# Expert token lists from one-hot products in SBUF, in place of scatters to DRAM

**Trace summary.** The page is one execution under the profiler, slowest core; times in us unless marked ns, Lnnn a source line. Parts: engine busy times, 40 slices in busy tenths (PEclk is TensorE's granted clock), DMA queues, the critical chain, the costliest instruction groups (busy, mean ns, idle before and its releaser), DMA issues.

```text
span 904.6 us, 23908 instructions
## 1 busy us (share of the span) xinstructions
PE 752.8 (83%) x7329; PEld 648.7 (72%) x7330; DVE 468.0 (52%) x1308; ACT 473.9 (52%) x1183; POOL 426.3 (47%) x384
## 2 busy tenths in 40 slices
PE   5799997879797984305688888899999999999994
PEld 4588885768686874203567777778888888888883
DVE  4758785878686786341144543453333333333331
ACT  4677874768585775032354454544444444444441
POOL 2012254656464755744356555554444444444422
PEclk9999998999899998557799999999999999999998
DMA  8202030303031111300433233222333333333322
GB/s 300 79 8 95 19 106 8 105 6 105 9 102 52 35 51 34 71 0 13 135 89 64 54 92 93 37 39 47 47 47 47 49 49 47 47 49 50 47 30 24
DMA packets 58305, 53.85 MB, mean 60 GB/s; under 512 B 29664, under 2 KB 52832, under 8 KB 56096
## 3 DMA queue, kind: packets, MB, share of 16 engines
q0 software_dynamic: 19072, 20.60, 14.0%
q1 hardware_dynamic: 38480, 27.58, 11.1%
q10 hardware_dynamic: 720, 5.24, 1.7%
HBM read 38.85 MB, written 14.55 MB: 59 GB/s over the span
## 4 chain that ended last, share of the span: by engine, by line
PE 59%; DMA 10%; issue 8%; DVE 8%; POOL 7%; ACT 3%; another core or an unknown queue 1%; SPq 1%; DVEq 1%; POOLq 0%; ACTq 0%
PE bank L451 17%; PE bank L452 17%; PE bank L453 17%; POOL lists L1364 5%; DMA lists<-entry,slot_of 4%; DMA out<-y_rows,add_ids 4%; PE bank L497 3%; PE bank L467 2%; PE bank L491 2%; DVE rows L1008 1%; PE bank L483 1%; ACT pt L782 1%; DMA add_ids<-lists 1%; DVE y_rows L1305 1%
## 5 line engine op out<-in xcount | busy, mean ns | idle before, releaser
L1290 DVE TENSOR_TENSOR pt<-probs 128x512 f16<-128x512 f32 x156 | 131.9, 848 | 268.8 <-ACT probs L916 268.8
L1461 POOL DMA_INDIRECT out<-y_rows,add_ids x78 | 125.1, 1604 | 209.7 <-DVE y_rows L1305 195.4
L915 ACT ACTIVATE probs<-bank 128x512 f16<-128x512 f32 x156 | 93.2, 597 | 226.0 <-PE bank L453 219.1
L451 PE MATMUL bank<-e_w,probs 128*128 x624 | 171.0, 274 | 20.6 <-DVE y_rows L1305 20.6
L451 PE MATMUL bank<-v_hi,e_w 128*128 128x256 f16 x624 | 172.7, 277 | 8.2 <-issue 5.0
L452 PE MATMUL bank<-v_lo,e_w 128*128 128x256 f16 x624 | 172.6, 277 | 0.0
L453 PE MATMUL bank<-v_hi,e_w 128*128 128x256 f16 x624 | 172.5, 276 | 0.0
L452 PE MATMUL bank<-e_w,probs 128*128 x624 | 170.9, 274 | 0.0
L453 PE MATMUL bank<-e_w,pt 128*128 x624 | 170.6, 273 | 0.0
L1364 POOL DMA_INDIRECT lists<-entry,slot_of x128 | 130.0, 1016 | 46.5 <-issue 40.3
L773 ACT ACTIVATE probs<-probs,low 128x128 f32<-128x128 f32 x256 | 99.2, 392 | 10.8 <-DVE low L975 10.8
(11 more groups left out here) (163 smaller groups left out, 1648.2 us busy)
## 6 DMA issues: line engine op xcount, KB each, us to landing
stage<-in_expert_w SPq DMA_DIRECT2D x11, 1024.0 KB
stage<-in_expert_w ACTq DMA_DIRECT2D x5, 1024.0 KB
e_w<-in_attn_w SPq DMA_DIRECT2D x3, 768.0 KB, 8.3
x_in<-in_x SPq DMA_DIRECT2D x8, 256.0 KB, 4.5
ctxt<-in_ctx_t SPq DMA_DIRECT2D x8, 256.0 KB, 2.7
x_res<-in_x SPq DMA_DIRECT2D x8, 256.0 KB
out<-x SPq DMA_DIRECT2D x8, 256.0 KB
normed<-rows SPq DMA_DIRECT2D x8, 256.0 KB
```

The lines of the kernel that those rows point to most:

```text
L451: pe.matmul(dst, left_hi, right_hi, start=first, stop=False, skip_group_check=check)
L915: act.activation(act_hi[:, q, :, :], flat, ACT.Gelu_apprx_tanh, scale=1.0 / W_SCALE).then_inc(gelu_hi_done, 1)
L1290: dve.tensor_tensor(act_lo[:, q, :, :], act_f[:, q % 2, :, :], act_hi[:, q, :, :], ALU.subtract).then_inc(act_ready, 1)
L1461: pool.indirect_dma_start(out=out_flat, out_offset=bass.IndirectOffsetOnAxis(ap=add_ids[:, sub, 0:1], axis=0), in_=y_out[:, sub, :], in_of ...
```

**Old kernel.**

| | before |
|---|---|
| median of 3 runs | 914.92 us (910.73 to 915.2) |
| the profiled execution's own time | 906.35 us |
| its span | 904.6 us |
| mean granted TensorE clock | 0.941 |
| busy: TensorE / VectorE / ScalarE / GpSimd | 83% / 52% / 52% / 47% |
| weight load of 128x128 float16 (L451 PEld) | 98 ns |
| chain that ended last: TensorE / DMA / issue / VectorE / GpSimd | 59% / 10% / 8% / 8% / 7% |

**Task.**

```python
x = x + xattn(layernorm(x), ctx, ctx, mask, WQ, WK, WV, WO)      # 16 batches x 128 tokens, 16 heads of 64
x = x + ffn(layernorm(x), router_w, up_w, down_w)

def ffn(x, router_w, up_w, down_w):                               # 8 experts, hidden 1024, top 4
    weights = softmax(einsum('bsd,de->bse', x, router_w))
    topk_weights, topk_indices = top_k(weights, 4)
    topk_weights = topk_weights / sum(topk_weights)
    h = gelu(einsum('bsd,edh->bseh', x, up_w))
    y = einsum('bseh,ehd->bsed', h, down_w)
    return sum(topk_weights[..., None] * take_along_axis(y, topk_indices), axis=2)
```

**Patch.** The scatters and `lists` are gone. For each pair and each of its 16 columns (batch, expert) a slot is split into a row (0 to 127) and a block of 128. `find_rows` makes a one-hot of the row, 128x128, and a one-hot of the block multiplied by the token id and by the gate in two float16 parts; 16 matmuls of 128x128 by 128x48 place ids and gates, and VectorE adds the two results to `collected` in SBUF. For pairs 0 to 5 `find_rows` runs on GpSimd, for pairs 6 and 7 on VectorE. After the last pair the lists are transposed, put in the order of the tiles by a product with a one-hot, and copied to `tile_id` and `tile_gate`, from which the gathers, the gates and the adds of all 39 tiles take their columns; the loads of ids for each tile are gone, and GpSimd's loop over tiles is unrolled. `EARLY` goes from 10 to 8: matrices 8 and 9 are split during the expert stage, as 10 to 15 are. The split of matrix 7 (`mat_low`) goes from VectorE to GpSimd. One gelu of two columns is put ahead of the expert stage.

```diff
@@ -42,12 +42,14 @@
 STEPS = PAIRS * HG
 TOK = 2 * SEQ
 TOKENS = BATCH * SEQ
+BLOCKS = TOKENS // P
+GATE_SCALE = 2048.0
 LIST_TILES = TOKENS // TOK
 ALL_TILES = EXPERTS * LIST_TILES
 TILES = (TOPK * TOKENS + EXPERTS * (TOK - 1)) // TOK
 MAT = 2048
 MATS = 2 * EXPERTS
...
@@ -323,6 +354,29 @@
         def apart(engine):
 
             engine.nop(nofuse=True)
+
+        def find_rows(engine, pair):
+
+            engine.wait_ge(routing, ROUTE_STEPS * pair + ROUTE_SLOTS)
+            apart(engine)
+            engine.tensor_copy(slot_float[:, :, :], slot_parts[:, :, :, :].rearrange("p k b e -> p k (b e)")).then_inc(row_ready, 1)
+            engine.wait_ge(row_ready, pair + 1)
+            apart(engine)
+            blocks = [P, 2 * EXPERTS, BLOCKS]
+            engine.tensor_tensor(block_gap[:, :, :], bcast(slot_start[:, :].unsqueeze(2), blocks),
+                                 bcast(block_start[:, :].unsqueeze(1), blocks), ALU.subtract).then_inc(gap_ready, 1)
+            for n in range(2 * EXPERTS):
+                found = engine.tensor_scalar(in_row[:, n, :], row_number[:, :], slot_row[:, n:n + 1], None, ALU.is_equal)
+            found.then_inc(in_row_ready, 1)
+            engine.wait_ge(gap_ready, pair + 1)
+            apart(engine)
+            engine.tensor_scalar(in_block[:, :, :], block_gap[:, :, :], 0.0, None, ALU.is_equal).then_inc(block_found, 1)
+            engine.wait_ge(block_found, pair + 1)
+            apart(engine)
+            full = [P, 2 * EXPERTS, 3, BLOCKS]
+            engine.tensor_tensor(spread[:, :, :, :], bcast(in_block[:, :, :].unsqueeze(2), full),
+                                 bcast(values[:, :, :, :].rearrange("p v b e -> p (b e) v").unsqueeze(3), full),
+                                 ALU.mult).then_inc(spread_ready, 1)
 
 
...
-            tile(0)
-            tile(1)
-            with sp.Fori(2, TILES - 2) as t:
-                tile(t)
-            for t in range(TILES - 2, TILES + 1):
-                tile(t)
             sp.wait_ge(add_done, 32 * TILES)
             sp.wait_ge(x2_stored, 16 * PAIRS)
 
...
+            def lists(i, g, kind, half_of):
+
+                dst = open_t(i, g, kind)
+                pair = PAIRS - 1 if kind in ("last0", "last1") else i - 2
+                pe.wait_ge(spread_ready, pair + 1)
+                pe.wait_ge(in_row_ready, pair + 1)
+                for b in range(2):
+                    for k in range(EXPERTS // 2):
+                        n = b * EXPERTS + half_of * (EXPERTS // 2) + k
+                        last = pe.matmul(dst[:, k * 3 * BLOCKS:(k + 1) * 3 * BLOCKS], in_row[:, n, :],
+                                         spread[:, n, :, :].rearrange("p v a -> p (v a)"),
+                                         start=b == 0 and k == 0, stop=b == 1, skip_group_check=True)
+                last.then_inc(t_full, 1)
+
             def slot(i, g):
 
...
                 if "ranks" in bank_uses(i, g):
                     ranks(i, g)
+                if "last0" in bank_uses(i, g):
+                    lists(i, g, "last0", 0)
+                    lists(i, g, "last1", 1)
 
             pe.wait_ge(ident_ready, 1)
             pe.wait_ge(xn_done, 2)
...
+            pe.wait_ge(split_done, 2)
+            for k, source in enumerate((list_id, list_gate)):
+                for side in range(2):
+                    n = 2 * k + side
+                    last = pe.transpose(sort_bank[0:ALL_TILES, n * P:(n + 1) * P],
+                                        source[:, :].rearrange("p (n a) -> p a n", a=2)[:, side, :], ident[:, :])
+            last.then_inc(sort_mm, 1)
...
+            pe.wait_ge(lists_copied, 1)
+            pe.wait_ge(table_math, SORT_STEP)
+            for n in range(4):
+                last = pe.matmul(sorted_bank[:, n * ALL_TILES:(n + 1) * ALL_TILES], list_t[:, n, :], one_hot_f[:, :],
+                                 start=True, stop=True)
+            last.then_inc(sort_mm, 1)
             pe.matmul(table_bank[0:1, 0:ALL_TILES], tile_col16[:, :], one_hot[:, :],
...
                 for g in range(HG):
                     slot(i, g)
-            for n in range(PAIRS, EARLY):
-                mat_scale(n)
-                mat_high(n)
+            act.activation(gelu_first[:, :], half[:, :], ACT.Gelu_apprx_tanh)
 
...
@@ -1071,25 +1118,42 @@
                 if number == 11:
                     step = dve.reciprocal(inv_mass[:, :], mass[:, :])
                 if number == 12:
+                    step = dve.scalar_tensor_tensor(out=gate[:, :, :], in0=chosen[:, :, :], scalar=GATE_SCALE,
+                                                    in1=wide(inv_mass[:, :], full, 2), op0=ALU.mult, op1=ALU.mult)
+
+                if number == 13:
                     if not isinstance(pair, int) or pair >= 1:
-                        dve.wait_ge(scattered, 16 * 2 * EXPERTS * pair)
-                    step = dve.tensor_tensor(entry[:, :, :, 1].bitcast(F32), chosen[:, :, :],
-                                             wide(inv_mass[:, :], full, 2), ALU.mult)
-
-                if number == 13:
+                        dve.wait_ge(spread_ready, pair)
+                    step = dve.tensor_copy(values[:, 1, :, :], gate[:, :, :])
+                if number == 14:
+                    step = dve.tensor_tensor(values[:, 2, :, :], gate[:, :, :], values[:, 1, :, :], ALU.subtract)
+
+                if number == 15:
                     dve.wait_ge(ids_next, pair + 1)
                     step = dve.scalar_tensor_tensor(out=place[:, :, :], in0=picked[:, :, :], scalar=0.0,
                                                     in1=wide(from_end[:, :], full, 2),
                                                     op0=ALU.is_equal, op1=ALU.mult)
-                if number == 14:
-                    step = dve.tensor_tensor(place[:, :, :], place[:, :, :], list_base[:, :, :], ALU.add)
-                if number == 15:
+                if number == 16:
                     dve.wait_ge(t_full, t_use(i, g, "ranks") + 1)
                     dve.tensor_tensor(slot_of[:, :, :], trans_bank[t_bank(i, g, "ranks")][:, 0:2 * EXPERTS]
                                       .rearrange("p (b e) -> p b e", b=2), place[:, :, :], ALU.add).then_inc(t_lo_done, 1)
-                if number in (15, 16):
-                    step = dve.tensor_tensor(picked_sum[:, :], picked_sum[:, :], picked[:, number - 15, :], ALU.add)
+                    dve.wait_ge(t_lo_done, t_use(i, g, "ranks") + 1)
+                    if not isinstance(pair, int) or pair >= 1:
+                        dve.wait_ge(in_row_ready, pair)
+                        apart(dve)
+                    step = dve.tensor_scalar(slot_low[:, :, :], slot_of[:, :, :], P - 1, None, ALU.bitwise_and)
+                if number == 17:
+                    step = dve.tensor_scalar(slot_block[:, :, :], slot_of[:, :, :], TOKENS - P, None, ALU.bitwise_and)
+                if number in (18, 19):
+                    step = dve.tensor_tensor(picked_sum[:, :], picked_sum[:, :], picked[:, number - 18, :], ALU.add)
                 step.then_inc(routing, 1)
+
+            def list_low(i, g, kind, half_of):
+
+                dve.wait_ge(t_full, t_use(i, g, kind) + 1)
+                part = collected[:, half_of * (EXPERTS // 2):(half_of + 1) * (EXPERTS // 2), :]
+                dve.tensor_tensor(part, trans_bank[t_bank(i, g, kind)][:, 0:EXPERTS // 2 * 3 * BLOCKS]
+                                  .rearrange("p (e n) -> p e n", n=3 * BLOCKS), part, ALU.add).then_inc(t_lo_done, 1)
 
             def slot(i, g):
                 next_x, routes, places = ("xn" in bank_uses(i, g), "logits" in bank_uses(i, g), g == 0 and "ranks" in bank_uses(i, g))
...
-                dve.wait_ge(mat_ready, QUARTERS * n)
-                dve.wait_ge(mat_hi_done, QUARTERS * (n + 1))
-                dve.tensor_tensor(mat_part(n, 1, 0, QUARTERS), mat_staged(n, 0, QUARTERS), mat_part(n, 0, 0, QUARTERS),
-                                  ALU.subtract).then_inc(mat_ready, QUARTERS)
-
             for g in range(HG):
                 slot(PAIRS - 1, g)
             slot(PAIRS, 0)
-            mat_low(PAIRS - 1)
+            dve.wait_ge(t_full, t_use(PAIRS - 1, 3, "list1") + 1)
+            find_rows(dve, PAIRS - 2)
             for g in range(1, HG):
                 slot(PAIRS, g)
 
...
             earlier, all_real, place_if_not, extra, spare, at = (order[:, k:k + 1] for k in range(6))
+            dve.wait_ge(t_full, t_use(PAIRS, 3, "list1") + 1)
+            find_rows(dve, PAIRS - 1)
             dve.wait_ge(routing, ROUTE_STEPS * PAIRS)
             table_step(1, dve.tensor_copy(pick_wide[:, :, :], wide(picked_sum[:, :], [P, EXPERTS, LIST_TILES], 2)))
+            for half_of in range(2):
+                list_low(PAIRS, 3, f"last{half_of}", half_of)
+            dve.wait_ge(t_lo_done, t_use(PAIRS, 3, "last1") + 1)
+            ids, high, low_part = (collected[:, :, v * BLOCKS:(v + 1) * BLOCKS] for v in range(3))
```

(192 more changed lines are left out.)

10 lines of the change are left out of this document (1 added, 9 removed).

**Predicted.** A serial chain of scatters, id loads and a gather after attention, then TensorE in the expert stage, were taken to bound the kernel. Terms -38 - 12 - 3 + 10 = -43 us gave 872 us, range 855 to 892.

**After the run.** Run time went down by 4.1%.

The changed kernel takes 874.71 us (median of 4 runs, 874.25 to 876.38) against 912.83 us (median of 4, 910.2 to 915.2): a ratio of 0.9594, 95% interval 0.956 to 0.9629, so 38 us faster.

The account below looks back on a forecast made before the run.

Parts of the forecast that it names:

- The transition: Between attention and expert stage: a new chain of about 22 us replaces 62; less 2 for pair 6, 38 us gained.
- the old chain: From first scatter after last attention work to first expert transposes, 374.65 to 436.34 us: 61.7 us with TensorE almost idle.
- The new chain: After attention: one-hots, 16 matmuls, collecting, transposing, ordering, copying and the first gather take about 22 us.
- Attention: Attention pairs: list products, more bank uses and longer VectorE routing cost an estimated 1.5 us a pair, 10 in all.
- GpSimd's own price: Attention pairs: 16 compares at half of 1,093 ns and three wider operations take some 14 us a pair, staying hidden.
- The forecast's opposite case: Attention: GpSimd's compares cost several times their price, holding VectorE back; 60 to 110 us lost, about 935 us; slower 0.06.
- Expert stage: Expert tiles: without loads of ids, 12 of 20.6 us of TensorE's waits for gated rows return, plus 3 at the end.

**Why the time fell by 38 us, and where the prediction was right.**

The forecast was 872 us; 874.7 us were measured. The sum behind it had the right main cause but several terms of the wrong size, which made up for one another; that it came within 3 us is in part luck.

**The main cause.** Between the last attention work and the second expert tile the kernel before ran a serial chain over DRAM: scatters by GpSimd one after the other, their landing, a load of ids, a gather. From the last residual add to tile 1's transposes it took 63.8 us, and without it 43.0: 20.7 us of the 31.4 by which the profiled executions differ. With the scatters, waits and loads of the last two pairs put back beside the one-hots, the kernel took 890.3 us (on a chip where the kernel before took 904.5), and tile 0 to tile 1 went from 13.0 back to 24.1 us (25.4 before).

**The transition, forecast at 38 us gained: 20.7.** The term that was mis-sized is the length of the old chain, by the reading of its two ends: 61.7 us of which about 22 were to stay. The forecast took the scatter at 374.65 us for the last pair's; it was still pair 6's, and the last pair's slots were only known at 390.5 us. It took the transposes at 436.34 us for the first of the expert stage; they were the second tile's, and tile 0's had come at 410.9 us. So VectorE's routing of the last pair was counted as scatter time, and tile 0's products as idle time. The new chain itself was priced well: 18.8 us from the last slots to tile 0's transposes, forecast 22, with the one-hots on VectorE 4.6 us (forecast at most 5.5, from a mean of 848 ns that mixes 150 subtractions of 0.69 us with six of 4.0 to 5.1). Waits that the forecast didn't name lie ahead of the last slots: GpSimd was busy with scatters of pair 6 when the last normalisation needed it, which kept VectorE waiting 6.14 us, and the landing of those scatters held the last pair's places. That stage got 6.6 us shorter; this is read from the two traces, and no run put it back.

**Attention, forecast at 10 us lost: 0.6 gained.** Two errors cancel. The list work costs more than estimated: without it in pairs 0 to 5, attention from the first residual add to the last took 272.1 us in place of 286.5. But the kernel before, with its scatters, took 288.2 there (284.2 in a second trace with the same attention), 12 to 16 us more than the kernel without list work, where the forecast took GpSimd's work to be hidden in both kernels. That these 12 to 16 us are the scatters' is argued: the kernels differ in smaller things too. GpSimd's own price was right: a compare takes 604 ns (forecast half of 1,093), and the steps of a pair, with a small copy ahead of them, 12.9 us (forecast 14):

```profile
L369 POOL TENSOR_SCALAR e_w<-row_number,slot_float 128x128 f16<-128x128 f16 x96 | 56.2, 604 | 0.0
...
L377 POOL TENSOR_TENSOR e_w<-e_w,values 128x768 f16<-128x768 f16 x6 | 9.3, 1552 | 0.9
...
L373 POOL TENSOR_SCALAR e_w<-block_gap 128x256 f16<-128x256 f32 x6 | 5.0, 841 | 0.0
L366 POOL TENSOR_TENSOR block_gap<-slot_float,block_start 128x256 f32<-128x256 f32 x6 | 3.7, 620 | 0.9
```

The cost reaches the path on TensorE and VectorE: of TensorE's waits in attention after the change, 10.3 us are transposes that wait for a bank from which VectorE still collects list products. A second part of the cost is VectorE's: its instructions that ran in attention beside GpSimd's splits of matrices took 19.1 us more in sum than others of their kind after the change, 8.3 before and 11.7 without the list work (worked out from the traces); how much of that lies on the path is not shown. The forecast's opposite case, that GpSimd's compares take several times their price and hold VectorE back, did not come about: the 157 instructions of VectorE that ran beside the compares took 0.3 us more in sum than others of their kind (each had at most one input tensor in SBUF).

**Expert stage, forecast at 15 us gained: 10.1.** The forecast put all 20.6 us in which TensorE waited for gated rows down to a load of ids that starts only when the add before it has landed, and expected 12 of them back. That holds for four of the 11 waits, 8.7 us. With the loads alone taken out of the line of adds, the kernel before got 8.6 us faster in the medians and 9.8 by the ratio, so this mechanism is shown. Of the rest, 11.7 us came from the splits of six matrices on GpSimd: beside each of them one subtraction of VectorE, ahead of the gated rows in its order, took 4.0 to 5.1 us in place of 0.69. The changed kernel splits eight matrices there and has eight such waits of 1.9 us, 15.3 in sum, so that 8.7 us went and nearly 4 came. TensorE's waits for gated rows fell from 20.6 to 15.6 us. In all six traces the long subtractions are those beside a split, and the others took at most 0.71 us; no run moved the split, so this rests on the rows alone. In sum 7.3 us come between tiles 1 and 38, of them 2.4 between tiles 1 and 2, and 2.8 at the end (forecast 3), where the last gated rows had waited 4.19 us for their load.

**The profile against the median.** The sum gives -43 us and the medians -38, but the profiled executions only -31. The runs of before spread over 14 us on one chip, and those with the scatters of attention gone over less than 5. What makes a run of before slower was not traced. The smaller parts of the change (the splits moved, the gelu put ahead) were not run by themselves.

**What to carry to other kernels.**

Before pricing a serial chain, find out which iteration each end of it belongs to: an instruction that comes once per pair or tile looks the same in every one, and the counts tell (here 38 of 39 tiles lay behind the mark). Work that a queue of small DRAM transfers does "off the path" must be priced by what else stands in that engine's queue and by what waits for the landing; here a kernel with it had about as long an attention as one with the arithmetic that replaced it. On the stretch that nothing overlaps, give the work to the engine that is fastest at it (4.6 us against 12.8), and elsewhere to the one that has time, after a look at what it slows beside it: a split on GpSimd that "has time" made one of VectorE's subtractions seven times as long (4.75 against 0.69 us), and TensorE waited for what came behind it.

**What the runs showed of the hardware that was not expected.**

A subtraction of 128x128 float32 on VectorE with both inputs in SBUF took 282 ns on average before and 1,490 ns after. In the trace after it runs beside GpSimd's split of a matrix in five of eight pairs and ends just after it:

```profile
185.88 2.13 POOL L1435 TENSOR_TENSOR e_w<-stage,e_w  x1
...
186.34 1.83 DVE L1098 TENSOR_TENSOR lead<-logit 128x128 f32<-128x128 f32 x1
```

The Trainium skill, "SBUF — State Buffer", section "Who interferes with whom", says that an instruction of VectorE with two SBUF inputs contends with one of GpSimd that reads SBUF. This row agrees: some 1.5 us on one instruction, in five pairs. So do the 128x512 subtractions of the expert stage: 4.74 to 4.77 us beside a split of 4.07 us, 0.69 us in the 148 other cases, though by the profile one of them began 0.12 us ahead of its split (455.45 against 455.57 us). One case does not: with the last scatters put back, the 128x128 subtraction took 280 ns beside a GpSimd compare that has one input in SBUF.

With the last scatters put back, the ten scatters of 128 entries ahead of the second gather were issued every 1.27 us, and what followed the last could start 10 us after its issue (412.64 to 422.68 us), a small load included.

The runs with many small scatters to DRAM spread widely (888.83 to 908.8 us with two buffers, 897.48 to 911.52 before); with only the last two pairs' scatters the spread was 0.75 us. In the trace of before eight waits in attention, 1.4 to 7.5 us each and 24.5 us in sum over the engines, have no releaser that the profile knows; the longest, of ScalarE, ends at 145.01 us. With two buffers for the ids of the adds there are nine (21.8 us), in the four traces without scatters in the attention loop none. So they go with the scatters; by which way stays open.
